# A top-k attention stream on one core: transposes in two PSUM banks, products of the first batch one head at a time, split down matmuls, and each tile's second removal behind its second maximum

## The chip, the cores and the metric

The kernel runs on one core of a Trainium2 chip. The metric is the device time of one execution in microseconds (us), lower is better. The core has five engines that run at the same time and meet only through semaphores: TensorE (PE) multiplies matrices and transposes, VectorE (DVE), ScalarE (ACT) and GpSimd (POOL) work on tiles, and SyncE (SP) issues DMAs. Every engine executes its own instruction list in order, so an instruction that waits also holds up everything behind it in that list.

## The reference, cut to what matters

Four transformer-like layers (L0 to L3) are applied in turn to x, of 4 batches x 512 tokens x 256 channels in float32. The change touches only the second half of L3: a cross attention in which every query keeps its 16 largest scores, and the gated feed-forward (FFN) behind it.

```
scores = einsum('bqhd,bkhd->bhqk', q, k) / sqrt(D)      # 16 heads, D = 16, 512 x 512 scores for a head
top_s, top_i = top_k(scores, 16)
o = einsum('bhqk,bhqkd->bqhd', softmax(top_s), v gathered at top_i)
x = x + (o @ w_co + b_co) * g_mca
u = (ln(x) * (1 + sc) + sh) @ w_m1 + b_m1               # 2048 columns: a | b
x = x + ((silu(a) * b) @ w_m2 + b_m2) * g_mlp
```

The kernel doesn't gather. VectorE finds the 8 largest scores of a row (max), writes a copy with these replaced by a very low number (match_replace, the first removal), finds the next 8 in the copy, and writes a second copy without those too (the second removal). The exponential of the scores minus the exponential of the second copy is zero everywhere but at the 16 largest, and goes through ordinary matrix products.

## The kernel before, in words

L0, L1, L2 and the windowed self-attention of L3 run first, up to about 2880 us, and are not changed. Then comes `top_layer`, one function for each engine, which is all that the change edits.

**Tiles.** A tile is 128 queries x 512 keys of one head. A batch has 64 tiles (`TILES`), the stream has 4 x 64 = 256. Tile i has the number c = i % 64 in its batch p = i // 64; four neighbouring tiles are four heads of the same queries (`G` = 4), 16 tiles a group of four heads. Every engine walks the same loop over i, and the numbers in the code say in which turn it does what.

**One tile on each engine.**
- PE: `scores(i + 2)` into one of three banks S, once ScalarE has read that bank (`s_free`); `transposes(i - 3)`, four 128x128 transposes of the probabilities `pn` into the one bank T[0], once ScalarE has copied the tile before out of it (`pT_act`); every fourth turn `products`, 16 matmuls that multiply four heads' turned probabilities with their values. The four heads lie in four different 32-column strips of the array and are issued alternately (the loop over r is inside the loop over k). In the trace one matmul in float32 makes two records.
- DVE (`tile`): max of the scores (L2099), then the second removal of tile i - 1 (L2086), then the first removal of tile i (L2104), a small tensor_scalar that gives -max (L2105), and the max of what is left (L2107). A removal makes two records, MATCH_VALUE_LOAD and MATCH_REPLACE8. Only in the first tile of a batch does the second removal of the tile before stand directly behind the maximum that it needs; there the first removal also stands directly behind its own max.
- ACT: exponential of the scores (L912), which waits until POOL has done tile i - 2; the copy of tile i - 3 out of T[0] (L924); exponential of the second copy (L917), which needs the second removal.
- POOL: `difference(i)` (L598), the subtraction of the two.

**Fillers.** Into the gaps of the stream the kernel puts work for neighbouring batches, tied to c. For c = 0 to 14 PE, ACT and DVE make queries, keys and values of batch p + 1. For p >= 1 the output projection and layer norm of batch p - 1 stand at c = 15 to 26. Its FFN follows: the up matmuls from c = 27 to 50; for each of 8 hidden chunks j ScalarE writes a tanh, a scaled copy and a biased copy, and POOL (`gated`) computes (tanh + 1) * copy * other half in three operations (L613, L615, L617), the last chunk in turn c = 51; the down matmuls (`down`, four query blocks in two parts of four matmuls each) stand at c = 52 to 59, the first of them behind a wait for all eight chunks (`hid_ready`), and DVE adds their results at c = 55, 57, 59, 61 (`ffn_added`). Batch 0 has no FFN beside it. Behind the last tile the FFN of batch 3 runs with nothing beside it; this is called the tail here.

**Per group** of 16 tiles ScalarE copies the sums out of bank O (`sums_out`), PE transposes them (`tokens`, into bank A[1]), DVE normalises them (`normalised`).

The order is written out by hand: nothing but the turn numbers in the code and the semaphores decides it.

Of the kernel before, what the change touches and what calls it, by code (L numbers as in the profile page):

```python
# [26 lines left out]
ALU = mybir.AluOpType  # L27
# [60 lines left out]
LEAD = 2  # L88

# [43 lines left out]
def four_layers(nc, ins, out):  # L133
    ctx = ExitStack()
    with ctx:
# [293 lines left out]

        def up_at(n):  # L430

            return 27 + (2 * n + 1) * 3 // 4
# [66 lines left out]
        def _(pool):  # L499
# [90 lines left out]
            def top_layer(L):  # L590
# [17 lines left out]
                def gated(f, j):  # L608
# [10 lines left out]
                for i in range(-TILES - 4, (B + 1) * TILES):  # L619
                    p, c = i // TILES, i % TILES  # L620
                    if c == 22 and p >= 1:
                        rstd_at(L, ffn_ln(p - 1))
                    if c == 60 and 0 <= p + 2 < B:
                        rstd_at(L, query_ln(p + 2))
# [9 lines left out]
                    if c == 62 and p >= 1:  # L634
# [37 lines left out]
        def _(act):  # L672
# [231 lines left out]
            def top_layer(L):  # L904
# [14 lines left out]
                def turned(j):  # L919
# [4 lines left out]
                    act.activation(hT[:, j % 8, :], T[0][:, :], ACT.Copy).then_inc(pT_act.handle, 1)  # L924
# [43 lines left out]
                def filler(p, c):  # L968
                    if p >= 1:
                        if c == 16:  # L970
                            attended(p - 1)
                        if c == 26:
                            ln_out(ffn_ln(p - 1), p - 1, 2)
# [13 lines left out]
                for i in range(-TILES - 4, (B + 1) * TILES):  # L987
# [3 lines left out]
                    if 0 <= i - LAG < B * TILES:  # L991
                        turned(i - LAG)
# [3 lines left out]
                    if i >= 20 and (i - 20) % 16 == 0 and (i - 20) // 16 < B * G:  # L996
                        sums_out((i - 20) // 16)
# [43 lines left out]
        def _(pe):  # L1041
# [455 lines left out]
            def top_layer(L):  # L1497
# [11 lines left out]

                def transposes(j):  # L1510
                    pe.wait_ge(pn_ready.handle, pn_ready.before(L, j + 1))
                    if j:
                        pe.wait_ge(pT_act.handle, pT_act.before(L, j))
                    for k in range(NT):
                        x = pe.transpose(T[0][:, k * P:(k + 1) * P], pn[:, j % 3, k * P:(k + 1) * P], ident[:, :])  # L1515
                    x.then_inc(pT_psum.handle, 1)

                def products(m):
# [6 lines left out]
                    for k in range(NT):  # L1525
                        for r in range(G):
                            x = mm(O[rows(r), t * P:(t + 1) * P], vzs[p % 2][:, k, head(G * (g % 4) + r), :], hT[:, (G * m + r) % 8, k * P:(k + 1) * P],
                                   start=k == 0, stop=k == NT - 1)
                    x.then_inc(pv_done.handle, 1)

                def tokens(g):
                    pe.wait_ge(ou_ready.handle, ou_ready.before(L, g + 1))
                    if g:
                        pe.wait_ge(tok_ready.handle, tok_ready.before(L, g))
# [913 lines left out]
```

## Time and profile before

| | us |
|---|---|
| median of 3 runs | 3857.26 (3850.78 to 3860.19) |
| the profiled execution's own time | 3848.22 |
| its span in the profile | 3846.4 |
| DVE busy over the span | 2031.8 (53%) |
| PE busy over the span | 3421.2 (89%) |
| first max of the stream to the last maximum's removal | 2907.03 to 3759.90 |
| tail, to the end of the span | 3759.90 to 3846.4 |

Busy shares of the whole span mix four layers. What bears on this change is read by stretch: how long a batch of 64 tiles takes, how much of that DVE works, and what clock PE was granted (PEclk 1.00 is the upper of its two levels, 2.4 GHz, and 0.50 the lower, 1.2 GHz). PE's busy time counts records from start to modelled end, also where the array is only partly used.

### The profile page before, as it was taken

To read this page: it belongs to the slowest core of one execution; us is meant where nothing else is said; L and a number is where in the kernel's file an instruction comes from. 1 tells how busy PE (TensorE), PEld (TensorE's weight loads), DVE (VectorE), ACT (ScalarE), POOL (GpSimd) and SP (SyncE) were. 2 spreads that over 40 slices of the span, in tenths; PEclk is the share of its full clock that TensorE was granted. 3 is DMA by queue.
4 is the path that set the end of the run, shared out by engine and by line. 5 is a ranking of instruction groups with operands and counts; after the bars stand their busy time and mean duration, and the time that the engine had idled before them with its cause. 6 is when DMAs were issued, how large, how long until landed. Compare 5 with 4: busy or idle time off the path is not lost.

```text
span 3846.4 us, 44953 instructions
## 1 busy us (share of the span) xinstructions
PE 3421.2 (89%) x16432; PEld 1750.3 (46%) x16432; DVE 2031.8 (53%) x4482; ACT 1584.8 (41%) x2671; POOL 616.9 (16%) x550
## 2 busy tenths in 40 slices
PE   7899898998899998999988998788789999999996
PEld 4333444333555555444344334466564444444444
DVE  3555454562121222466544664144447899898982
ACT  1444444443211121344544444122225567566562
POOL 1000000000000000000000000000003346455464
PEclk8999999998899998899999999787777589888798
DMA  2000000000100001000000000200000000000000
GB/s 91 6 6 1 1 1 6 1 1 30 76 1 5 5 8 72 0 6 6 1 1 1 6 1 1 101 1 0 0 0 12 1 6 1 6 1 6 1 1 11
DMA packets 11417, 46.55 MB, mean 12 GB/s; under 512 B 1376, under 2 KB 5728, under 8 KB 9568
## 3 DMA queue, kind: packets, MB, share of 16 engines
q1 hardware_dynamic: 10656, 42.00, 3.0%
q8 instruction: 114, 1.87, 0.2%
q0 software_dynamic: 576, 2.10, 0.2%
q14 instruction: 71, 0.58, 0.0%
HBM read 42.00 MB, written 2.10 MB: 11 GB/s over the span
## 4 chain that ended last, share of the span: by engine, by line
PE 70%; DVE 11%; ACT 8%; POOL 5%; issue 5%; DMA 1%; another core or an unknown queue 0%; DVEq 0%; SPq 0%; POOLq 0%; ACTq 0%
PE S L1179 13%; PE O L1193 6%; PE A L1697 5%; PE S L1508 4%; ACT pT L739 3%; PE A L1156 3%; PE T L1707 3%; PE S L1431 2%; PE S L1156 2%; PE T L1515 2%; PE T L1290 2%; PE T L1234 2%; DVE tmp L2086 2%; PE T L1280 2%; DVE tmp L2104 2%
## 5 line engine op out<-in xcount | busy, mean ns | idle before, releaser
L739 ACT ACTIVATE pT<-S 128x512 f32<-128x512 f32 x1024 | 558.1, 596 | 921.7 <-PE S L1179 920.6
L1898 DVE TENSOR_REDUCE negmax<-S 128x1 f32<-128x512 f32 x512 | 353.3, 690 | 720.1 <-PE A L1156 569.4
L598 POOL TENSOR_TENSOR pn<-probs 128x512 f32<-128x512 f32 x256 | 325.0, 1273 | 411.1 <-ACT probs L917 404.8
L1179 PE MATMUL S<-W 32*128 32x512 f32 x1024 | 347.2, 659 | 48.9 <-ACT pT L739 47.4
L1179 PE MATMUL S<-stk 32*128 32x512 f32 x1024 | 345.6, 645 | 46.5 <-ACT pT L739 44.8
L1898 DVE TENSOR_REDUCE negmax<-A 128x1 f32<-128x512 f32 x512 | 348.2, 680 | 0.0
L1156 PE MATMUL S<-stk 32*128 32x512 f32 x512 | 306.0, 679 | 12.7 <-DVE negmax L1898 5.5
L1156 PE MATMUL A<-stk 32*128 32x512 f32 x512 | 306.0, 679 | 0.0
L1156 PE MATMUL S<-W 32*128 32x512 f32 x512 | 293.0, 652 | 5.3 <-issue 4.1
L1156 PE MATMUL A<-W 32*128 32x512 f32 x512 | 293.8, 654 | 0.0
L1515 PEld LDWEIGHTS T<-ident,pn 128*128 128x128 f32 x1024 | 128.5, 162 | 247.9 <-issue 170.5
L924 ACT ACTIVATE pT<-T 128x512 f32<-128x512 f32 x256 | 153.0, 598 | 181.8 <-PE T L1515 179.2
L917 ACT ACTIVATE probs<-tmp,nmax 128x512 f32<-128x512 f32 x256 | 184.6, 721 | 68.9 <-DVE tmp L2086 68.8
L2099 DVE MAX8 top<-S 128x8 f32<-128x512 f32 x256 | 175.7, 686 | 70.2 <-PE S L1508 68.8
L1179 PEld LDWEIGHTS S<-W 32*128 32x128 f32 x1024 | 112.1, 188 | 208.0 <-ACT pT L739 118.5
L1179 PEld LDWEIGHTS S<-stk 32*128 32x128 f32 x1024 | 112.3, 184 | 205.9 <-ACT pT L739 129.5
L1515 PE MATMUL T<-ident,pn 128*128 128x128 f32 x1024 | 200.8, 328 | 5.8 <-ACT pT L924 5.8
L1508 PE MATMUL S<-stk 32*128 32x512 f32 x256 | 185.2, 819 | 20.8 <-ACT probs L912 20.0
L912 ACT ACTIVATE probs<-S,nmax 128x512 f32<-128x512 f32 x256 | 176.1, 688 | 46.2 <-POOL pn L598 30.1
L1508 PE MATMUL S<-stk,W 32*128 32x512 f32 x256 | 165.7, 731 | 22.6 <-ACT probs L912 22.0
L542 POOL TENSOR_SCALAR rstd<-mv 128x4 f32<-128x4 f32 x34 | 7.8, 229 | 1074.6 <-DVE mv L1941 1046.6
L2107 DVE MAX8 top<-tmp 128x8 f32<-128x512 f32 x256 | 177.9, 695 | 0.0
(355 smaller groups left out, 5985.1 us busy)
## 6 DMA issues: line engine op xcount, KB each, us to landing
W<-in_w SPq DMA_DIRECT2D x4, 2048.0 KB, 12.9
cx<-in_ctxT SPq DMA_DIRECT2D x12, 512.0 KB, 3.7
W<-in_w SPq DMA_DIRECT2D x1, 4358.0 KB, 14.4
W<-in_w SPq DMA_DIRECT2D x1, 3328.0 KB, 16.5
stk<-in_pw SPq DMA_DIRECT2D x2, 1536.0 KB, 6.6
W<-in_w SPq DMA_DIRECT2D x1, 3072.0 KB, 15.0
stk<-in_pw SPq DMA_DIRECT2D x1, 2304.0 KB, 9.0
x_all<-in_x SPq DMA_DIRECT2D x4, 512.0 KB, 14.7
```

The costliest lines, as they stand in the source:

```text
L598: pool.tensor_tensor(pn[:, i % 3, :], probs[:, i % 2, :], probs2[:, i % 2, :], ALU.subtract).then_inc(pn_ready.handle, 1)
L739: act.activation(hT[:, i % 8, :], S[i % 2][:, :], ACT.Exp, scale=QSC).then_inc(exp_ready.handle, 1)
L912: act.activation(probs[:, i % 2, :], S[i % NS][:, :], ACT.Exp, bias=nmax[:, c:c + 1], scale=QSC).then_inc(s_free.handle, 1)
L917: act.activation(probs2[:, i % 2, :], rest[:, 1, i % 2, :], ACT.Exp, bias=nmax[:, c:c + 1], scale=QSC).then_inc(exp_ready.handle, 1)
L1156: mm(F[i % 2][:, :], q[rows(r), g, t * P:(t + 1) * P], k[rows(r), g, :], start=True, stop=True).then_inc(first_psum.handle, 1)
L1179: mm(S[i % 2][:, :], k[rows(r), g, t * P:(t + 1) * P], q[rows(r), g, :], start=True, stop=True).then_inc(second_psum.handle, 1)
L1193: x = mm(O[rows(r), :], vzs[p % 2][:, t, head(G * (gg % 4) + r), :], hT[:, (G * s + r) % 8, :], start=t == 0, stop=t == NT - 1)
L1508: mm(S[i % NS][:, :], q[rows(r), g, t * P:(t + 1) * P], k[rows(r), g // 2, :], start=True, stop=True).then_inc(scores_ready.handle, 1)
L1515: x = pe.transpose(T[0][:, k * P:(k + 1) * P], pn[:, j % 3, k * P:(k + 1) * P], ident[:, :])
L1697: x = mm(A[i % 2][:, :], W[:, o:o + P], comb[k], start=k == 0, stop=k == 3)
L1898: dve.tensor_reduce(negmax[:, gg % 2, t, row:row + 1], F[i % 2][:, :], AX.X, ALU.max, negate=True).then_inc(max_ready.handle, 1)
L2107: step.did(dve.max(tp[:, 8:16], r1))
```

## The change

The turns of most steps move by one or two, and five things change in kind.

```diff
+SINGLE = TILES
+BACK = 4
+DOWN_AT = {53: (0, 0), 54: (1, 0), 55: (0, 1), 56: (1, 1), 58: (2, 0), 59: (2, 1), 60: (3, 0), 61: (3, 1)}
+ADD_AT = {56: 0, 57: 1, 60: 2, 62: 3}
+        turns = []
+        for i in range(B * TILES + 32):
+            if 0 <= i - LAG < B * TILES:
+                turns.append(("tile", i - LAG))
+            if i >= 24 and (i - 24) % 16 == 0 and (i - 24) // 16 < B * G:
+                turns.append(("group", (i - 24) // 16))
+        TB = [T[0], A[1]]
+        def turn_bank(kind, i):
+            return TB[turn_of[kind, i] % 2]
         def up_at(n):
-            return 27 + (2 * n + 1) * 3 // 4
+            return 28 + (2 * n + 1) * 3 // 4
# POOL, gated
-                    step.did(pool.tensor_scalar(e, e, 1.0, None, ALU.add))
-                    step.wait()
                     step.did(pool.tensor_tensor(e, e, gate_in[:, j % 2, :], ALU.mult))
                     step.wait()
+                    step.did(pool.tensor_tensor(e, e, gate_in[:, j % 2, :], ALU.add))
+                    step.wait()
                     pool.tensor_tensor(hid[:, j, :], ups[j % 2], e, ALU.mult).then_inc(hid_ready.handle, 1)
# ACT
-                    if 0 <= i - LAG < B * TILES:
-                        turned(i - LAG)
+                    if 0 <= i - BACK < B * TILES:
+                        turned(i - BACK)
# PE
+                def bank_free(kind, i):
+                    n = turn_of[kind, i]
+                    if n >= 2:
+                        what, last = turns[n - 2]
+                        r = pT_act if what == "tile" else tok_ready
+                        pe.wait_ge(r.handle, r.before(L, last + 1))
                 def transposes(j):
                     pe.wait_ge(pn_ready.handle, pn_ready.before(L, j + 1))
-                    if j:
-                        pe.wait_ge(pT_act.handle, pT_act.before(L, j))
+                    bank_free("tile", j)
+                    bank = turn_bank("tile", j)
                     ...
+                def one_product(j):
+                    p, g, t, r = j // TILES, j // 16, j % 16 // G, j % G
+                    pe.wait_ge(pT_act.handle, pT_act.before(L, j + 1))
+                    if j % 16 == 0 and g:
+                        pe.wait_ge(ou_ready.handle, ou_ready.before(L, g))
+                    if j % TILES == 0:
+                        pe.wait_ge(v_ready.handle, v_ready.before(L, 2 * p + 2))
+                    for k in range(NT):
+                        x = product(p, g, t, r, k)
+                    if r == G - 1:
+                        x.then_inc(pv_done.handle, 1)
                 def down(f, t, part):
-                    if part == 0:
-                        if t == 0:
-                            pe.wait_ge(hid_ready.handle, hid_ready.at(L, f, NH))
-                        if t >= 2:
-                            pe.wait_ge(ffn_read.handle, ffn_read.at(L, f, t - 1))
+                    if t == 0 and part == 0:
+                        pe.wait_ge(sil_ready.handle, sil_ready.at(L, f, NH))
+                        pe.wait_ge(up_raw.handle, up_raw.at(L, f, NH))
+                        pe.wait_ge(hid_ready.handle, hid_ready.at(L, f, 4))
+                    if t == 0 and part:
+                        pe.wait_ge(hid_ready.handle, hid_ready.at(L, f, NH))
+                    if t >= 2 and part == 0:
+                        pe.wait_ge(ffn_read.handle, ffn_read.at(L, f, t - 1))
                     ...
-                            if c == 27 + h * 3 // 4:
+                            if c == 28 + h * 3 // 4:
                                 up(p - 1, h // 2, h % 2)
-                        if 52 <= c < 60:
-                            down(p - 1, (c - 52) // 2, c % 2)
+                        if c in DOWN_AT:
+                            down(p - 1, *DOWN_AT[c])
-                    if i >= 8 and i % G == 0 and (i - 8) // G < B * 16:
-                        products((i - 8) // G)
-                    if i >= 22 and (i - 22) % 16 == 0 and (i - 22) // 16 < B * G:
-                        tokens((i - 22) // 16)
+                    if 0 <= i - 6 < SINGLE:
+                        one_product(i - 6)
+                    if i >= 9 and i % G == 1 and SINGLE // G <= (i - 9) // G < B * 16:
+                        products((i - 9) // G)
+                    if i >= 24 and (i - 24) % 16 == 0 and (i - 24) // 16 < B * G:
+                        tokens((i - 24) // 16)
# DVE
                 def tile(i):
-                    if c == 0 and i:
-                        second_removal(i - 1)
-                        dve.wait_ge(rest_ready.handle, rest_ready.before(L, i))
+                    if c == 0:
                         step.reset()
                     ...
                     step.did(dve.max(tp[:, 0:8], s[:, :]))
                     first8 = step.n
-                    if c:
-                        second_removal(i - 1)
                     dve.wait_ge(dve_step, first8)
                     step.did(dve.match_replace(r1, tp[:, 0:8], s[:, :], LOWEST))
                     dve.tensor_scalar(nmax[:, c:c + 1], tp[:, 0:1], -QSC, None, ALU.mult).then_inc(max_ready.handle, 1)
                     step.wait()
                     step.did(dve.max(tp[:, 8:16], r1))
                     last8[0] = step.n
+                    second_removal(i)
```

`SINGLE` = 64, so only the first batch's tiles use `one_product`: the four matmuls of one head in every turn, in place of 16 matmuls of four heads in every fourth. Tiles 64 to 255 keep `products`, one turn later. The shifts that are left out above: sums 20 to 22, tokens 22 to 24 and normalised 23 to 25 in their 16-turn cycles; `ln_turn` of the FFN's norm 25 to 26, its two outputs 26 to 27, `applied` 23 to 24; the next batch's statistics at c = 58 and their use at 60 (60 and 61 before); the FFN's adds by `ADD_AT`; POOL's reciprocal root from 22 to 23 and 60 to 59, its output DMA from 62 to 63.

## Rows read from the trace of the kernel before

**Rows 1.** Batches 0-3: stretch, us, busy us of PE, PEld, DVE, ACT, POOL; PEclk; DMA.
```profile
2907.03:3109.96 202.93, 196.88 (x867) 89.10 (x867) 178.74 (x469) 120.89 (x201) 83.78 (x67) 0.64 0.01 3
3109.96:3326.75 216.79, 200.69 (x1113) 99.71 (x1112) 193.51 (x501) 139.80 (x231) 118.18 (x95) 0.90 0.01 3
3326.75:3542.01 215.26, 201.09 (x1113) 99.38 (x1112) 191.44 (x489) 140.07 (x233) 117.53 (x94) 0.90 0.01 3
3542.01:3759.90 217.89, 201.30 (x1068) 99.54 (x1066) 190.37 (x488) 133.62 (x222) 114.21 (x91) 0.83 0.01 3
```

**Rows 2.** The same view within batch 2: c = 2-15, 16-29, 30-50, 51-63.
```profile
3332.88:3370.52 37.64, 37.45 (x217) 17.71 (x216) 37.61 (x101) 30.51 (x51) 17.74 (x14) 1.00 0.01 1
3370.52:3418.21 47.69, 42.24 (x216) 21.68 (x216) 46.33 (x121) 26.95 (x44) 19.09 (x17) 0.75 0.00 1
3418.21:3486.66 68.45, 66.64 (x379) 28.76 (x380) 57.92 (x150) 49.96 (x86) 50.20 (x39) 1.00 0.00 1
3486.66:3542.01 55.35, 48.63 (x257) 27.97 (x258) 44.02 (x107) 29.20 (x49) 27.31 (x22) 0.88 0.00 1
```

**Rows 3.** Timeline of DVE where batch 3 begins: start us, duration us, instruction.
```profile
3540.25 0.69 DVE L2107 MAX8 top<-tmp 128x8 f32<-128x512 f32 x1
3541.05 0.09 DVE L2086 MATCH_VALUE_LOAD tmp<-top,tmp 128x8 f32 x1
...
3542.01 0.70 DVE L2099 MAX8 top<-S 128x8 f32<-128x512 f32 x1 [0.21 <-DVE tmp L2086]
3542.74 0.09 DVE L2104 MATCH_VALUE_LOAD tmp<-top,S 128x8 f32 x1
...
3543.54 0.69 DVE L2107 MAX8 top<-tmp 128x8 f32<-128x512 f32 x1
3544.15 0.68 DVE L2099 MAX8 top<-S 128x8 f32<-128x512 f32 x1
3544.74 0.07 DVE L2086 MATCH_VALUE_LOAD tmp<-top,tmp 128x8 f32 x1
...
3546.79 0.68 DVE L2099 MAX8 top<-S 128x8 f32<-128x512 f32 x1
```

**Rows 4.** Timeline of PE in batch 0: a filler, then the stream alone.
```profile
2941.60 1.03 PE L1572 MATMUL T<-W,cx 128*128 128x256 f32 x4
...
2952.64 2.07 PE L1508 MATMUL S<-stk 32*128 32x512 f32 x2
...
2955.69 1.94 PE L1527 MATMUL O<-pT,vz 128*32 128x128 f32 x32
2957.55 2.07 PE L1508 MATMUL S<-stk 32*128 32x512 f32 x2
```

**Rows 5.** Timeline of PE in the windowed self-attention of L3.
```profile
2817.78 1.92 PE L1449 MATMUL O<-pT,vz 128*32 128x128 f32 x8
2819.62 2.07 PE L1431 MATMUL S<-stk 32*128 32x128 f32 x8
...
2850.49 1.15 PE L1431 MATMUL S<-stk 32*128 32x128 f32 x8
...
2852.16 1.06 PE L1449 MATMUL O<-pT,vz 128*32 128x128 f32 x8
2853.15 1.15 PE L1431 MATMUL S<-stk 32*128 32x128 f32 x8
```

**Rows 6.** Timeline of DVE at the down matmuls of batch 2.
```profile
3506.49 0.70 DVE L2099 MAX8 top<-S 128x8 f32<-128x512 f32 x1 [6.37 <-PE S L1508]
```

**Rows 7.** POOL by line, 2950 to 3800 us: busy us, mean ns, idle before.
```profile
L613 POOL TENSOR_SCALAR W<-W 128x512 f32<-128x512 f32 x27 | 40.3, 1493 | 9.9 <-ACT BB L961 9.8
...
L615 POOL TENSOR_TENSOR W<-W 128x512 f32<-128x512 f32 x26 | 33.0, 1270 | 2.2
```

**Rows 8.** Timeline of PE in the tail: the down matmuls of batch 3.
```profile
3824.34 6.12 PE L1621 MATMUL T<-W,hid 128*128 128x256 f32 x16 [7.37 <-POOL hid L617]
3830.29 3.62 PE L1621 MATMUL A<-W,hid 128*128 128x256 f32 x16
```

More of the change, by code:

```diff
@@ L633, in top_layer @@
                             gated(p - 1, j)
-                    if c == 62 and p >= 1:
+                    if c == 63 and p >= 1:
                         b = p - 1
@@ L923, in turned @@
                         act.wait_ge(pv_done.handle, pv_done.before(L, j // G - 1))
-                    act.activation(hT[:, j % 8, :], T[0][:, :], ACT.Copy).then_inc(pT_act.handle, 1)
+                    act.activation(hT[:, j % 8, :], turn_bank("tile", j)[:, :], ACT.Copy).then_inc(pT_act.handle, 1)
                 def sums_out(g):
@@ L971, in filler @@
                             attended(p - 1)
-                        if c == 26:
+                        if c == 27:
                             ln_out(ffn_ln(p - 1), p - 1, 2)
@@ L985, in filler @@
                             values(p + 1, c // 2 - 5)
-                for i in range(-TILES - 4, (B + 1) * TILES):
+                for i in range(-TILES - 6, (B + 1) * TILES):
                     p, c = i // TILES, i % TILES
@@ L1526, in products @@
                         for r in range(G):
-                            x = mm(O[rows(r), t * P:(t + 1) * P], vzs[p % 2][:, k, head(G * (g % 4) + r), :], hT[:, (G * m + r) % 8, k * P:(k + 1) * P],
-                                   start=k == 0, stop=k == NT - 1)
+                            x = product(p, g, t, r, k)
                     x.then_inc(pv_done.handle, 1)
+                def one_product(j):
[6 more added lines that the diff above has]
+                    for k in range(NT):
+                        x = product(p, g, t, r, k)
+                    if r == G - 1:
+                        x.then_inc(pv_done.handle, 1)
                 def tokens(g):
                     pe.wait_ge(ou_ready.handle, ou_ready.before(L, g + 1))
-                    if g:
-                        pe.wait_ge(tok_ready.handle, tok_ready.before(L, g))
+                    bank_free("group", g)
                     for t in range(NT):
-                        x = pe.transpose(A[1][:, t * P:(t + 1) * P], top_ou[:, g % 2, t * P:(t + 1) * P], ident[:, :])
+                        x = pe.transpose(turn_bank("group", g)[:, t * P:(t + 1) * P], top_ou[:, g % 2, t * P:(t + 1) * P], ident[:, :])
                     x.then_inc(tok_psum.handle, 1)
@@ L1655, in top_layer @@
                 pe.wait_ge(vz2_ready.handle, vz2_ready.before(3, 2))
-                for i in range(-TILES - 4, (B + 1) * TILES):
+                for i in range(-TILES - 6, (B + 1) * TILES):
                     p, c = i // TILES, i % TILES
@@ L2191, in filler @@
                     if 0 <= p + 2 < B:
+                        if c == 58:
+                            stats(p + 2)
                         if c == 60:
-                            stats(p + 2)
-                        if c == 61:
                             applied(query_ln(p + 2), p + 2)
-                for i in range(-TILES - 4, (B + 1) * TILES):
+                for i in range(-TILES - 6, (B + 1) * TILES):
                     p, c = i // TILES, i % TILES
@@ L2200, in top_layer @@
                         tile(i)
-                    elif i == B * TILES:
-                        second_removal(i - 1)
-                    if i >= 23 and (i - 23) % 16 == 0 and (i - 23) // 16 < B * G:
-                        normalised((i - 23) // 16)
+                    if i >= 25 and (i - 25) % 16 == 0 and (i - 25) // 16 < B * G:
+                        normalised((i - 25) // 16)
                     filler(p, c)
```

29 lines of the change are left out of this document (17 added, 12 removed).

## The prediction

> **What bounds the kernel now.** I read the page first: PE is busy for 89% of the span and DVE for 53%, but these mix four layers, and only the last 940 us are edited. So the second view is the busy time by stretch, one row for each batch of 64 tiles [rows 1]. Batches take 202.9, 216.8, 215.3 and 217.9 us, and DVE works 178.7, 193.5, 191.4 and 190.4 us of them: DVE idles only 24.2, 23.3, 23.8 and 27.5 us. PE looks fuller (196.9 to 201.3), but its clock is 0.64 in batch 0. The third view cuts one batch into parts [rows 2]. For c = 2-15 DVE is busy 37.61 of 37.64 us, for c = 16-29 46.33 of 47.69: DVE sets the pace. For c = 30-50 (up matmuls, gating on POOL) it works 57.9 of 68.5, for c = 51-63 (down matmuls) 44.0 of 55.4. Fourth, the timelines. A DVE tile takes 2.64 us from max to max (3544.15 to 3546.79) [rows 3]. In batch 0 without fillers PE is at the lower clock and needs 3.05 us for scores and transposes (2952.64 to 2955.69) and 1.86 for the 16 products of four tiles [rows 4], 3.52 a tile: there PE is the bound. In the down stretch DVE waits 6.37 us at once for scores [rows 6], which stand in PE's queue behind the wait for the last hidden chunk.
>
> **Part 1, the order on DVE.** Work is neither added nor removed, but two neighbours become dependent in every tile. Before, the removal of tile i - 1 lay between the max and the first removal of tile i, and the next max lay between the second maximum and its removal. Where batch 3 begins the old kernel has both new neighbourhoods once [rows 3]. Second maximum to its own removal: 3540.25 to 3541.05, 0.80 us, where an independent instruction follows after 0.61 (3543.54 to 3544.15). Max to its own removal: 3542.01 to 3542.74, 0.73, against 0.59 (3544.15 to 3544.74). The loads take 0.09 in place of 0.07, twice. Together 0.19 + 0.14 + 0.04 = 0.37, so a DVE tile takes 3.01 us, 23.7 us more in a batch. The bounds are 0 (the wait costs nothing) and 0.37; I take 0.37, as these are the same instructions with the same waits. The four batch starts already pay it, and the removed wait and reset: -0.6 each.
>
> The Trainium skill (VectorE: DVE Perf Modes, "The DRAIN you can't avoid") reports that eight chained copies took the same time with a semaphore wait behind each as with one at the end. By it this part would cost nothing; the 0.80 against 0.61 in [rows 3] contradicts it for max and removal.
>
> DVE's need becomes 178.7 + 23.7 - 0.6 = 201.8, then 216.6, 214.5 and 213.5, in sum 846.4 against the 852.9 us that the stream takes now. So nearly all the idle time must vanish for the stream merely to stay equal. What remains of it:
>
> **Part 2, single products in batch 0.** The window attention of L3 has the same PE pattern: scores, four transposes, one head's product. One head's 8 records take 1.84 us at the lower clock (2817.78 to 2819.62) and 0.99 at the upper (2852.16 to 2853.15) [rows 5], as much as four heads' 32 records together (1.86) [rows 4]: the strips no longer overlap. Scores and transposes take 1.67 at the upper clock (2850.49 to 2852.16). A tile is then 1.67 + 0.99 = 2.66 us of PE at the upper clock and 3.05 + 1.84 = 4.89 at the lower, beside DVE's 3.01. So all depends on the clock. In that stage PE starts each of the four batches at the lower clock, rises after 3 to 7 single products and stays there to the end of the scores. Here PE would idle for 0.35 of 3.01 us; I take it that the clock stays up all the same, but for one drop at c = 58 and 60, where DVE's statistics and norm hold the stream. Two or three tiles at 4.89 cost 4 us. For c = 6 to 13 a filler of about 0.95 us comes on top (its group lasts 1.03) [rows 4]: 2.66 + 0.95 = 3.6, over DVE's pace by 0.6, eight times, 4.8. The first tiles wait about 1 for scores. Batch 0: 201.8 + 9.8 = 211.6, against 202.9: +8.7. The gain from the clock (3.52 to 3.01 a tile) is eaten by part 1 on the tiles that ran at 2.64 and by this.
>
> **Part 3, the FFN beside batches 1 to 3.** In c = 30-50 POOL and ACT form a ring over three tiles: exponential, tanh and copy, second exponential, difference, three gating operations, difference. Its pace is seen in 68.45 / 21 = 3.26 us a tile [rows 2]. A 1.493 us tensor_scalar becomes a 1.270 us tensor_tensor [rows 7], -0.22 in each of seven rings, so 66.9 us. DVE's own need there is 57.92 + 21 x 0.37 = 65.7, which leaves it 1.2 idle. The Trainium skill (GPSIMD Engine Reference, 4.1 "Engine selection") holds two-input operations on GpSimd for about twice as slow as VectorE's and one-input ones for near line rate, which would make this exchange a loss; the means in [rows 7] say the reverse, and the forecast uses those.
>
> In c = 51-63 DVE idles 11.3 us [rows 2]. Afterwards the first two down parts need only four chunks, and PE meets the last chunk's wait in turn 55. POOL's gating starts there at about the time when ScalarE may begin tile 54; it takes 3 x 1.27, and the scores of tiles 55 to 57 are already in their banks, 9 us of DVE work. PE then needs 1.8 for a down part and 1.1 for scores before DVE runs out. So the stall hides, even if PE's wait drops its clock; I leave 0.8. What is late next is DVE, busy with the adds. Add 0.6 where the batch begins and 1.4 for c = 16-29, as now. Idle 4.0: batch 1 220.6, batch 2 218.5 (+3.8, +3.2). Batch 3 has no fillers up to c = 14 and bursts of products: PE there goes to 3.52 a tile at the lower clock. Less 0.6 for its start, plus 4 for that: 220.9 (+3.0).
>
> **Part 4, two banks, the later copy, the moved turns.** The copy wait leaves PE's path, but PE isn't the bound at 3.01 and its wait for ScalarE's copy was hidden by the scores; cost and gain nil up to c = 63, 0.8 us in the tail, where transposes and copies alternate. Without that cover the worst is one tile's wait for `normalised`, 0.6 us sixteen times, 10 us, held in the range. Queries, adds, norms and the output DMA (one of each batch, POOL's queue, behind the same add) issue as many instructions as before.
>
> **Part 5, the tail.** Eight gatings at -0.22: -1.8. The first two of eight down parts (16 of 64 records) run before the last chunk; 16 records cost 5.95 at the start (3824.34 to 3830.29), 3.45 later [rows 8]. Between the two, taken 5.5, since PE then doesn't come out of an idle stretch. With 0.8 for the banks -8.1.
>
> **Sum.** 8.7 + 3.8 + 3.2 + 3.0 - 8.1 = +10.6, on the profiled execution's 3848.2 (span 3846.4 and 1.8 around it): 3858.8. The median of the runs shown is 9 us higher, 3857.3, so there: 3868.
>
> **Rivals.** (a) *The idle time vanishes.* If batch 0 keeps its clock and no ring or start is left over, the stream takes DVE's 846.4, -6.5, and the tail -8.1: 3843. For it: DVE is the bound in most parts. Against: POOL's ring at 3.2 a tile is slower than DVE, and PE's 3.6 in c = 6-13. (b) *The dependent neighbours cost nothing.* With DVE at 2.64, batch 0 takes 178.7 + 7.7 + 8 = 194.4, batches 1 to 3 keep about 12 us idle (16 in batch 3): 205.5, 203.4 and 206.4; with the tail 51 us less: 3806. That is where the skill's rule on chained copies leads; rows 3 speak against it. (c) *The clock of batch 0 doesn't hold: slower.* Place: PE in c = 14-63. Price: 4.89 - 3.01 = 1.88 us a tile. It decides when DVE's longer tile lets PE idle enough. In batch 0 PE at the lower clock shows no idle time and yet the clock stays down [rows 4], so fullness alone doesn't raise it; what speaks for the upper one is [rows 5] alone, where PE has no gaps. A drop at each of five interruptions (three normalisations, statistics, norm), five tiles each, is 25 x 1.88 = 47, less the 4 counted: 3911. Down all the time: 94 more, about 3960.
>
> **Chances.** Forecast 0.60, (a) 0.15, (b) 0.05, (c) 0.20, of which a third is the full case. Within the forecast the drops, the ring and the bank wait move it by about 12 us either way. Low end 3838, under (a); high end 3908, nearly the partial case of (c). What a measurement can tell from no change is 0.3%, 11.6 us: below 3845.7 lie (a), (b) and a sliver, 0.22; within it half of the forecast, 0.32; above it 0.46.
>
> **What would show it.** DVE's max-to-max spacing in c = 2-15 of batches 1 and 2: 3.01 right, 2.64 wrong. The load behind L2107's maximum 0.80 after it in every tile. PEclk of batch 0 above 0.9 and 0.99 us for one head's product: part 2; 0.5 there: (c). L613 at 1.27. No DVE wait over 3 us at the down matmuls. Tail near 78 us.

## The result, and the profile after

The changed kernel takes 3899.99 us (median of 4 runs, 3897.98 to 3904.4) where the kernel before takes 3855.52 (4 runs). The ratio is 1.0117, 95% interval 1.0103 to 1.0132: 44.5 us slower. The forecast of 3868 had the sign, but only 10.6 of the 44.5 us. The measured time lies inside the stated range of 3838 to 3908, near its upper end.

The profiled execution took 3901.15 us, 52.9 more than the profiled one before (3848.22, which lies 7.3 us under the median of its four runs). Its batches by the view of busy time by stretch; columns as in [rows 1], which has the same rows of before:

```profile
2911.96:3119.46 207.50, 190.52 (x882) 102.94 (x881) 188.88 (x468) 123.21 (x199) 83.63 (x67) 0.91 0.01 3
3119.46:3351.43 231.97, 208.79 (x1100) 103.57 (x1098) 206.76 (x502) 137.86 (x231) 117.01 (x94) 0.89 0.01 3
3351.43:3586.68 235.25, 213.43 (x1113) 104.75 (x1112) 203.07 (x490) 138.83 (x231) 116.72 (x93) 0.85 0.01 3
3586.68:3818.39 231.71, 208.77 (x1068) 102.15 (x1066) 201.31 (x489) 135.44 (x222) 114.15 (x91) 0.79 0.01 3
3358.12:3400.51 42.39, 39.41 (x245) 19.04 (x234) 40.44 (x101) 30.08 (x51) 19.38 (x16) 1.00 0.01 1
3400.51:3455.56 55.05, 46.05 (x203) 23.20 (x202) 51.90 (x122) 26.27 (x42) 19.18 (x16) 0.63 0.00 1
3455.56:3534.02 78.46, 73.98 (x380) 31.55 (x379) 60.57 (x150) 48.65 (x84) 47.72 (x39) 0.89 0.00 1
3534.02:3586.68 52.66, 47.29 (x256) 27.01 (x255) 43.74 (x106) 29.09 (x48) 26.96 (x21) 0.92 0.00 1
```

The first four rows are the batches: +4.6, +15.2, +20.0 and +13.8 us. The stream starts 4.9 us later (2911.96 against 2907.03), in layers that the change does not touch, and why is open. The tail is 5.5 us shorter (81.0 against 86.5). The last four rows are batch 2 cut as in [rows 2]. c = 2-15 rose by 4.8, to the pace of VectorE's new tile; c = 16-29 by 7.4; c = 30-50 by 10.0; c = 51-63 fell by 2.7. So batch 2 pays most where the up matmuls run, and there VectorE idles 17.9 of 78.5 us: it isn't the bound. Batches 1 and 3 pay 7.7 and 7.8 us in that part, and 7.5 and 8.3 in c = 16-29.

The timeline of VectorE shows the new order in one tile (start us, duration us, instruction), and four of its waits in batch 1:

```profile
3259.95 0.26 DVE L2156 RECIPROCAL rden<-A 128x16 f32<-128x16 f32 x1 [1.52 <-PE A L1576]
3265.27 0.09 DVE L2131 MATCH_VALUE_LOAD tmp<-top,tmp 128x8 f32 x1 [2.48 <-ACT probs L934]
3314.09 0.70 DVE L2142 MAX8 top<-S 128x8 f32<-128x512 f32 x1 [3.51 <-PE S L1525]
3319.77 0.42 DVE L2207 TENSOR_TENSOR res<-T,BB 128x256 f32<-128x256 f32 x1 [2.60 <-PE T L1664]
3606.10 0.69 DVE L2148 MAX8 top<-tmp 128x8 f32<-128x512 f32 x1
...
3606.90 0.09 DVE L2131 MATCH_VALUE_LOAD tmp<-top,tmp 128x8 f32 x1
3607.57 0.69 DVE L2142 MAX8 top<-S 128x8 f32<-128x512 f32 x1
3608.29 0.09 DVE L2145 MATCH_VALUE_LOAD tmp<-top,S 128x8 f32 x1
...
3610.55 0.69 DVE L2142 MAX8 top<-S 128x8 f32<-128x512 f32 x1
```

Max to max is 2.98 us (3607.57 to 3610.55). The load behind the second maximum stands 0.80 after it, the load behind the max 0.72, as the forecast took them from [rows 3] (0.80 and 0.73).

TensorE and ScalarE at c = 41 of batch 1 and TensorE at its down matmuls, by the timeline:

```profile
3255.04 0.66 PE L1540 MATMUL T<-ident,pn 128*128 128x128 f32 x4
3257.51 0.69 ACT L929 ACTIVATE probs<-S,nmax 128x512 f32<-128x512 f32 x1 [2.12 <-POOL pn L615]
3258.10 0.59 ACT L941 ACTIVATE pT<-A 128x512 f32<-128x512 f32 x1
3258.83 1.08 PE L1576 MATMUL A<-ident,x_all 128*128 128x128 f32 x4 [3.14 <-ACT pT L941]
3259.71 3.62 PE L1650 MATMUL T<-xnT,W 128*128 128x512 f32 x4
3263.37 0.69 ACT L982 ACTIVATE W<-T,hbias 128x512 f32<-128x512 f32 x1 [4.68 <-PE T L1650]
...
3314.47 1.89 PE L1664 MATMUL A<-W,hid 128*128 128x256 f32 x8
3316.30 1.12 PE L1525 MATMUL S<-stk,W 32*128 32x512 f32 x2
3317.84 1.89 PE L1664 MATMUL T<-W,hid 128*128 128x256 f32 x8
```

This is the stall that the forecast did not have. `tokens` (L1576, turn 40) takes the bank of the tile before the last, tile 36, and so needs ScalarE's copy of it (L941). With `BACK` = 4 that copy stands in ScalarE's turn 40 too, not 39, behind an exponential (L929) that waits 2.12 us for POOL, which is at its gating. TensorE stands for 3.14 us, its up matmuls (L1650) then come at the lower clock, 3.62 us for four records (at 3253.03 two took 1.02), and ScalarE waits for them 4.68 us, DVE for `tokens` 1.52 and for ScalarE's second exponential 2.48. The tiles c = 41 to 45 last 5.23, 5.35, 5.89, 3.45 and 3.93 us.

### The profile page after: what moved, and what is told of

It is laid out like the page before. It is cut to its first block, busy times and chain, and to the rows that moved or that the text cites. A ratio compares the mean times of both kernels' runs of the same rounds, so it can differ in the third digit from the quotient of the medians.

```text
span 3899.4 us, 44956 instructions
## 1 busy us (share of the span) xinstructions
PE 3448.5 (88%) x16432; PEld 1778.7 (46%) x16432; DVE 2078.1 (53%) x4482; ACT 1585.8 (41%) x2671; POOL 612.3 (16%) x550
## 4 chain that ended last, share of the span: by engine, by line
PE 68%; DVE 15%; ACT 7%; POOL 4%; issue 3%; DMA 1%; another core or an unknown queue 0%; DVEq 0%; SPq 0%; POOLq 0%; ACTq 0%
PE S L1196 13%; PE O L1210 6%; PE A L1742 5%; ACT pT L756 3%; PE A L1173 3%; DVE tmp L2145 3%; PE T L1752 2%; PE S L1448 2%; DVE tmp L2131 2%; PE S L1173 2%; DVE top L2148 2%; DVE top L2142 2%; PE S L1525 2%; PE T L1307 2%; PE T L1251 2%
## 5 line engine op out<-in xcount | busy, mean ns | idle before, releaser
L1196 PE MATMUL S<-stk 32*128 32x512 f32 x1024 | 346.9, 647 | 46.5 <-ACT pT L756 44.7
L1173 PE MATMUL S<-stk 32*128 32x512 f32 x512 | 307.2, 681 | 12.0 <-DVE negmax L1943 5.1
L929 ACT ACTIVATE probs<-S,nmax 128x512 f32<-128x512 f32 x256 | 176.0, 688 | 216.8 <-DVE nmax L2146 167.2
L1525 PE MATMUL S<-stk 32*128 32x512 f32 x256 | 157.9, 708 | 20.1 <-ACT probs L929 18.8
L2145 DVE MATCH_REPLACE8 tmp<-top,S 128x512 f32<-128x512 f32 x256 | 174.0, 680 | 0.0
L2131 DVE MATCH_REPLACE8 tmp<-top,tmp 128x512 f32<-128x512 f32 x256 | 173.0, 676 | 0.3 <-issue 0.3
L1210 PE MATMUL O<-pT,stk 128*32 128x512 f32 x1024 | 147.2, 649 | 2.3 <-ACT pT L756 2.3
```

Of the source, the lines that this page charges most:

```text
L1173: mm(F[i % 2][:, :], q[rows(r), g, t * P:(t + 1) * P], k[rows(r), g, :], start=True, stop=True).then_inc(first_psum.handle, 1)
L1196: mm(S[i % 2][:, :], k[rows(r), g, t * P:(t + 1) * P], q[rows(r), g, :], start=True, stop=True).then_inc(second_psum.handle, 1)
L1210: x = mm(O[rows(r), :], vzs[p % 2][:, t, head(G * (gg % 4) + r), :], hT[:, (G * s + r) % 8, :], start=t == 0, stop=t == NT - 1)
L1525: mm(S[i % NS][:, :], q[rows(r), g, t * P:(t + 1) * P], k[rows(r), g // 2, :], start=True, stop=True).then_inc(scores_ready.handle, 1)
L2131: dve.match_replace(rest[:, 1, i % 2, :], top[:, i % 2, 8:16], rest[:, 0, i % 2, :], LOWEST).then_inc(rest_ready.handle, 1)
L2145: step.did(dve.match_replace(r1, tp[:, 0:8], s[:, :], LOWEST))
```

## The experiments

Each median below is set against the kernel before, timed again beside it: 3858.12 us (e1 to e4), 3856.87 (e5 to e8), 3854.86 (e9 to e11) and 3857.11 (e12). Two kernels of different groups are compared by their distances to it.

**e1: the changed kernel with VectorE's old order.**

```diff
-                    if c == 0:
+                    if c == 0 and i:
+                        second_removal(i - 1)
                         ...
+                    if c:
+                        second_removal(i - 1)
                     dve.wait_ge(dve_step, first8)
                     ...
-                    second_removal(i)
```

> The changed kernel, with only VectorE's order put back: the second removal of tile i - 1 between the max and the first removal of tile i. Theory O (the two dependent neighbours cost 0.34 us in every tile on which VectorE is the bound): tiles go back from 2.98 to 2.64 us; c = 2-29 of batches 1 and 2 give back 28 x 0.34 = 9.5 each, batch 3 and the rest some 9 each, batch 0 about 14, in all some 45 us: ratio to the kernel before 0.998 to 1.003. Rival R (the losses are turns of PE, ScalarE and VectorE that now wait for each other, and VectorE's order hardly matters): only some 15 us come back, ratio 1.007 to 1.010.

3879.7 us (6 runs), ratio 1.0057, 1.004 to 1.0073: 23 us less than the changed kernel, and still 22 over the kernel before. Half of the loss is not the order. The ratio falls between the ranges of the two theories, so neither is right by itself: the stall at c = 41 to 43 stays, with 7.65, 4.11 and 7.12 us in batch 1. The six runs scatter over 25 us, and the profiled one (3865.98) is the lowest.

**e2: the kernel before with the new order alone** (the same lines, the other way round).

> The kernel before, with only the second removal moved directly behind its own maximum. Theory O: +0.34 us on the tiles that ran at 2.64, about 150 of 256, less what ScalarE gains by getting the second copy earlier: +35 to +45 us, ratio 1.009 to 1.012, max-to-max spacing 2.98. Rival R: PE at the lower clock and POOL's ring hide it, +0 to +12 us, ratio 1.000 to 1.003.

3896.35 us (6 runs), ratio 1.01, 1.0083 to 1.0117: 38 us slower. The order alone costs nearly what the whole change does. From the profile (execution of 3877.51 us, the lowest of its runs) batch 0:

```profile
2908.40:3112.80 204.40, 194.97 (x862) 87.91 (x861) 188.69 (x469) 121.44 (x199) 82.99 (x67) 0.64 0.01 3
```

The clock is 0.64 as before, and only 1.5 us were added, less than batch 0 varies by itself (in e9 and e11, which leave it as before, it takes 205.2): there the slower TensorE hides the longer tile. Batches 1 to 3 take 226.7, 220.8 and 228.7.

**e3: the changed kernel with the copy one turn earlier**, `BACK = 4` to `BACK = 3`, as before the change.

> The changed kernel with ScalarE's copy of a turned tile in turn i - 3 again (BACK = 3), both banks kept. Theory T (with the copy at i - 4, the transposes of a group of sums, which now share the two banks, wait for a copy that ScalarE makes in the same turn; this is what the 5.2, 5.4 and 5.9 us tiles at c = 41 to 43 are, and 8.7 us at c = 41 of batch 0): these tiles go back to about 3.6, 3.0 and 3.0, 8 us in each of batches 1 to 3 and 5 in batch 0: -25 us, ratio about 1.005. Rival: then ScalarE waits for PE's transposes of the same turn in every tile, and nothing or less is gained, ratio 1.011 or more.

3874.05 us (5 runs), ratio 1.004, 1.0026 to 1.0054: 29 us less by one constant. Batches 0 to 3 take 211.3, 221.7, 221.3 and 221.3. By stretch, c = 30-50 of batches 1 and 2:

```profile
3227.08:3291.19 64.11, 63.24 (x354) 27.18 (x347) 60.45 (x150) 47.04 (x80) 47.51 (x39) 1.00 0.00 1
3448.99:3516.30 67.31, 66.45 (x375) 29.14 (x375) 60.43 (x150) 48.08 (x82) 47.61 (x39) 0.97 0.00 1
```

In place of 72.3 and 78.5 us, and the clock of batch 2's stretch is 0.97 in place of 0.89. The tile c = 41 takes 3.60 in place of 5.23, c = 42 to 44 take 2.99 each; over the five tiles from c = 41 that is 8.3 us less in batch 1, 9.1 in batch 2 and 7.6 in batch 3. The gain expected in batch 0 did not come: its tile c = 41 still takes 8.47 us, c = 57 takes 8.61 in place of 6.10, and the batch is 3.8 us longer; the tail is 3.0 us longer too (84.0). So the later copy gains a little there and loses over 34 in batches 1 to 3. The two banks by themselves, with the copy in its old turn, do not stall the up matmuls.

**e4: the changed kernel with the adds one turn later**, `ADD_AT = {57: 0, 58: 1, 61: 2, 63: 3}`.

> The changed kernel with the four FFN adds of VectorE at c = 57, 58, 61, 63 in place of 56, 57, 60, 62. Theory M (an add one turn behind its down part makes VectorE wait 2.6 us for PE, which is a turn of 3.4 us behind; before, it was two turns): -4 to -6 us in each of batches 1 to 3, ratio 1.007 to 1.009. Rival: PE with 1.9 us of down part in a turn is the bound there anyway, so the wait only moves to the next scores: ratio 1.011 to 1.012.

3892.32 us (4 runs), ratio 1.0087, 1.007 to 1.0104: about 10 us less. c = 51-63 take 54.8, 49.5 and 49.4 in place of 56.6, 52.7 and 52.5. In the timeline above the add L2207 waited 2.60 us for its down matmuls (L1664, to 3319.7): `ADD_AT` puts an add one turn behind its second down part, where the kernel before leaves two.

**e5: the changed kernel with four heads' products throughout**, `SINGLE = 0`.

> The changed kernel with SINGLE = 0: batch 0 again multiplies four heads in every fourth turn. Theory C (one head a turn keeps PE's clock up; the granted clock of batch 0 was 0.64 before and 0.91 with it, but at VectorE's new 2.98 us a tile that buys little): the clock of batch 0 falls to about 0.64 and the batch takes 204 to 212 us in place of 207.5, ratio 1.010 to 1.013. Rival (the higher clock is worth its 3.5 - 3.0 us on each of 50 tiles also here): batch 0 takes 25 us more, ratio 1.018.

3896.27 us (4 runs), ratio 1.0098, 1.0082 to 1.0115. With a tile of 2.98 us the single products gain nothing, and the kernel is 5 us faster without them: batch 0 is 203.0 without and 207.5 with them.

**e6: the kernel before with the single products alone** (`one_product(i - 5)` for i < 64).

> The kernel before, with only the first batch's products one head a turn (tile j in turn j + 5). Theory C: at VectorE's old 2.64 us a tile the clock stays up for most of c = 14-63 and the batch takes 190 to 196 us in place of 202.9, -7 to -12 us, ratio 0.997 to 0.998. Rival K (PE at 2.66 us a tile has no slack, gaps drop the clock and tiles then take 4.89): batch 0 takes 210 us or more, ratio 1.002 or more.

3842.14 us (9 runs), ratio 0.996, 0.9948 to 0.9972: 15 us faster. Batch 0:

```profile
2911.58:3100.68 189.10, 184.09 (x889) 100.12 (x889) 176.95 (x469) 126.89 (x201) 83.69 (x67) 0.95 0.01 4
```

189.1 in place of 202.9 us at a clock of 0.95 in place of 0.64. The clock effect of part 2 is real. With VectorE's tile at 2.64 it is worth 13.8 us against the profiled batch before, and 15 by the medians.

**e7 and e8: the changed kernel with the old order and `BACK = 3`**, in e7 with e4's adds too.

> The changed kernel with three things put back or moved: VectorE's old order, ScalarE's copy at i - 3, the adds at c = 57, 58, 61, 63. What stays new: single products, two banks, the split down matmuls, the gating without tensor_scalar. If the losses add up by stretch (old order: tiles of 2.64; copy: 8 us at c = 41-45; adds: 3 us a batch), the batches take 195, 209, 210 and 211 us and the run 3815 to 3830 us, ratio 0.989 to 0.993, under both kernels. Rival: with VectorE faster, PE's turns of 3.4 us at the down matmuls and POOL's ring bind, and no more than the sum of the two single gains is had: 3852, ratio 0.999.

> As the one before, but the adds at c = 56, 57, 60, 62 as in the changed kernel. If a late add is worth 3 us a batch also with the old order, 8 to 10 us more than that one; the rival, that with the old order VectorE meets the adds later and the margin matters less: within 3 us of it.

e7: 3853.76 us (10 runs, 3827.45 to 3876.62), ratio 0.9991, 0.9969 to 1.0012. e8: 3856.66 (10 runs, 3854.33 to 3862.65), ratio 1.0002, 0.9992 to 1.0011. The 3815 to 3830 expected of e7 were reached by single runs (3827.45, the profiled one, and 3830.05) and not by the median. The adds' later turn is worth 2.9 us between the two, as the rival said, and that is within the scatter of e7. With the old order and the old copy, the rest of the change is worth nothing, though e6, e9 and e11 show gains in its parts. Two stretches of e8 in batch 1, c = 0-1 and c = 16-29:

```profile
3115.94:3124.94 9.00, 9.00 (x30) 5.37 (x29) 5.54 (x13) 3.31 (x6) 2.53 (x2) 0.50 0.01 2
3171.14:3221.74 50.60, 44.74 (x222) 24.03 (x222) 47.47 (x120) 28.26 (x47) 21.10 (x18) 0.72 0.04 11
```

The start of batch 1 is wholly at the lower clock, with TensorE busy all the time. And in batch 0 the tiles c = 25, 41 and 57 take 9.34, 9.47 and 6.83 us; in e6, where a group is handed over two turns earlier, c = 23, 39 and 55 take 5.31, 3.26 and 3.25. That led to e12. Why e7 scatters over 49 us stays open.

**e9: the kernel before with split down matmuls** (turns 52 to 55 and 57 to 60, so that every add stays two turns behind its second part; the output DMA moves to c = 63).

```diff
+DOWN_AT = {52: (0, 0), 53: (1, 0), 54: (0, 1), 55: (1, 1), 57: (2, 0), 58: (2, 1), 59: (3, 0), 60: (3, 1)}
+ADD_AT = {56: 0, 57: 1, 60: 2, 62: 3}
```

> The kernel before with only the split of the down matmuls: parts at c = 52 (0,0), 53 (1,0), 54 (0,1), 55 (1,1), 57, 58, 59, 60, the waits as in the changed kernel, adds at c = 56, 57, 60, 62, so that every add stands two turns behind its part, and the output DMA at c = 63. Theory S (the stall at the down matmuls goes, as forecast, if the adds keep two turns of distance): c = 51-63 falls from 61, 55, 55 us to 53, 50, 49, the tail by 4 to 6 us, -18 to -24 us, ratio 0.994 to 0.995. Rival (PE is the bound there, the stall only spreads): -5 us, from the tail alone, ratio 0.9985.

3838.17 us (4 runs), ratio 0.9956, 0.9941 to 0.9972: 17 us faster. That is just short of the 18 to 24 expected. In the profiled execution, the slowest of the four by 9 us, batch 1's c = 51-63 fall from 61.3 to 55.3 and batch 2's from 55.4 to 52.3, the tail from 86.5 to 82.1, while batch 3 takes 227.9.

**e10: the kernel before with single products, split down matmuls and the new gating**, old order, old bank, old turns.

> The kernel before with the single products of batch 0, the split down matmuls with adds two turns behind, and the gating without tensor_scalar; VectorE's order, the one bank, ScalarE's copy at i - 3 and all other turns as before. If the parts add: -15 (single, as measured), -20 (split), -6 (gating) = -41 us, ratio 0.989 to 0.990. Rival (the gains overlap in the same stretches): -25 us, ratio 0.9935.

3816.11 us (4 runs, 3814.52 to 3817.7), ratio 0.99, 0.9885 to 0.9916: 39 us faster than before, 83 faster than the changed kernel. All four batches by stretch:

```profile
2910.95:3100.01 189.06, 184.04 (x889) 100.06 (x889) 176.93 (x468) 126.89 (x201) 83.70 (x67) 0.95 0.01 4
3100.01:3311.72 211.71, 199.76 (x1092) 99.98 (x1091) 193.74 (x502) 139.03 (x232) 115.91 (x94) 0.93 0.01 4
3311.72:3516.77 205.05, 194.78 (x1113) 97.26 (x1112) 190.18 (x489) 139.71 (x232) 115.59 (x93) 0.93 0.01 4
3516.77:3734.10 217.33, 204.84 (x1068) 100.56 (x1066) 191.00 (x488) 133.19 (x222) 112.64 (x91) 0.81 0.01 3
```

Batches of [rows 1]: 202.93, 216.79, 215.26 and 217.89; the tail is 78.5 in place of 86.5. The three parts add up: 15 + 17 + 7 (e11) are 39. From e8 this kernel differs only in the bank, the turns moved with it and the adds' distance, and by the medians it is 38.5 us faster; in the profiled executions 18.1 of it lie in batch 0 and 16.5 in batch 1, where e8 has its hand-overs and its lower clock. Of the 18.1 the three tiles of the hand-over make 13.8 (9.34 + 9.47 + 6.83 against 5.31 + 3.25 + 3.26 at c = 23, 39 and 55). Which of the moved turns costs what beyond that is open.

**e11: the kernel before with the new gating alone** (tanh * g, then + g, in place of + 1, then * g).

> The kernel before with only POOL's gating as tanh * g + g, two tensor_tensor in place of tensor_scalar and tensor_tensor. By the trace (1.270 against 1.493 us): 7 rings x 0.22 in three batches and 8 x 0.22 in the tail, -6 us, ratio 0.998 to 0.999. Rival (one-input operations are the cheaper ones, as the Trainium skill's GPSIMD Engine Reference, 4.1 Engine selection, has it): slower, or no change, ratio 1.000 or more.

3847.86 us (10 runs), ratio 0.9977, 0.9967 to 0.9987: 7 us faster. The stretch c = 30-50 of batches 1 to 3 takes 63.5, 67.5 and 63.5 us where it took 64.6, 68.5 and 64.5, about 1 us less each. The tail, which was to gain 1.8, takes 88.1 in this execution, 1.6 more. So where the other half of the 7 us lies is open.

**e12: e3, and in batch 0 the single products one turn and the copy of the sums two turns earlier.**

```diff
-                    if 0 <= i - 6 < SINGLE:
-                        one_product(i - 6)
+                    if 0 <= i - 5 < SINGLE:
+                        one_product(i - 5)
+                    if i >= 20 and (i - 20) % 16 == 0 and (i - 20) // 16 < G:
+                        sums_out((i - 20) // 16)
-                    if i >= 22 and (i - 22) % 16 == 0 and (i - 22) // 16 < B * G:
+                    if i >= 22 and (i - 22) % 16 == 0 and G <= (i - 22) // 16 < B * G:
```

> The changed kernel with BACK = 3 (3874 us, batch 0 211.3 us), and in batch 0 alone each single product one turn earlier (turn i - 5) and ScalarE's copy of the sums two turns earlier (turn 20 of its 16-turn cycle, where the kernel before has it). Theory H (hand-over): the tiles c = 25, 41 and 57 of batch 0 take 5.04, 8.47 and 8.61 us because the next group's first single product waits 1.88, 3.42 and 2.70 us for the copy of the sums (bank O), and behind the two longer waits PE's records come at the lower clock. Then these three tiles go to 3.0 to 3.6 us, batch 0 takes 199 us (12 less), its mean granted clock is over 0.93, batches 1 to 3 stay within 2 us, and the time is 3862, ratio to before 1.001. Rival D: with a VectorE tile of 2.98 us TensorE idles 0.3 us in every tile, and this alone lets the clock fall somewhere in the batch, whatever stands at the hand-over: batch 0 stays at 208 us or more with a clock under 0.92, and the time at 3871 or more. Rival W: the wait only moves to the transposes of the sums (tokens): tiles c = 24 to 26 and 40 to 42 keep 3 us or more over VectorE's pace.

3869.29 us (10 runs, 3864.56 to 3878.59), ratio 1.0037, 1.0023 to 1.005. The place was right, the gain was given back. The wait in question, on TensorE in the changed kernel (timeline):

```profile
3033.47 1.88 PE L1545 MATMUL O<-pT,vz 128*32 128x128 f32 x8 [3.41 <-ACT x_all L948]
3035.28 2.07 PE L1525 MATMUL S<-stk 32*128 32x512 f32 x2
...
3086.93 1.88 PE L1545 MATMUL O<-pT,vz 128*32 128x128 f32 x8 [3.41 <-ACT x_all L948]
```

The first single product of a group stands in turn 22, as does the copy of the last group's sums (L948), so TensorE waits 3.41 us for it, and what follows comes at the lower clock (scores 2.07 in place of 1.12 us). At c = 25 the same wait is 1.43 us, and there the product keeps the upper clock (1.03 us for its 8 records). The tiles c = 41 and 57 take 8.70 and 6.10. In e12 that wait is 0.43 and the three tiles take 3.62, 3.61 and 3.61. Batch 0 and the two first stretches of batch 1 in e12:

```profile
2913.48:3114.72 201.24, 186.94 (x878) 99.87 (x877) 188.86 (x469) 124.02 (x199) 83.78 (x67) 0.93 0.01 3
3114.72:3125.55 10.83, 10.83 (x36) 6.48 (x36) 6.57 (x17) 3.57 (x6) 2.53 (x2) 0.50 0.01 3
3125.55:3173.55 48.00, 47.57 (x230) 23.30 (x228) 40.69 (x102) 31.74 (x53) 18.80 (x15) 0.89 0.03 11
```

Batch 0 is 10.1 us shorter than in e3. But here the clock fell at the end of batch 0 and did not come back until batch 1 was on its way: c = 0-15 of batch 1 take 58.8 us where e3 takes 49.1. By the medians 3.7 us are left of the gain. So the theory of the hand-over held for its tiles and batch 0, its total of 3862 did not. Under rival D the clock would have fallen within the batch for the idle time in each tile alone; in the 42 tiles from c = 16 to 57 it stayed at the upper level. Rival W fell with the three tiles. At the end of batch 0 TensorE waits for scores in both, 2.61 us in e3 and 1.99 in e12. In e3 its records are at the upper clock again about 4 us later, before batch 1 starts; in e12 they stay at the lower one for some 33 us, to 3136, though TensorE is busy nearly all the time. Why they differ is open.

## Why the prediction was right or wrong

**Part 1 had the tile right.** Tile 2.98 forecast as 3.01, spacings 0.80 and 0.72 forecast as 0.80 and 0.73. Rival (b), that the dependent neighbours cost nothing, fell with e2. By the rule on the wait in the Trainium skill (VectorE: DVE Perf Modes, "The DRAIN you can't avoid") e2 would have been within 0.3% of before; it is 38 us slower, and the measurement decides for these instructions.

**Part 2 had the mechanism right, and one place wrong.** The clock of batch 0 rose from 0.64 to 0.91, and e6 shows that the single products do it. The forecast put the only drops at c = 58 and 60 (4.72 and 5.30 us, 4.1 over pace in sum; 4 had been counted). The costly ones are at the hand-over between groups: 5.7 + 3.1 us over pace at c = 41 and 57. The 4.8 us for TensorE at c = 6 to 13 were too much: c = 2-15 take 44.2, 2.4 over 14 tiles of 2.985. So batch 0 came to 207.5 where 211.6 was forecast, from other terms. Of rival (c) a part happened, two drops of one to two tiles each, not five of five; the stream never stayed down.

**Part 3 had the gating step right, the ring near, and two waits wrong.** The ring's 66.9 us compare with 64.1, 67.3 and 66.8 in batches 1 to 3 of e3. The forecast took the pace from batch 2 alone; in batches 1 and 3 the kernel before needs 64.6 and 64.5 us for the same tiles, not 68.45, and e11 gains 1.0 there, not 1.5. So that the numbers come near is in part luck. The gating step itself measures what was taken, by POOL's groups by line in the changed kernel from 3005 to 3860 us (busy us, mean ns, idle before):

```profile
L615 POOL TENSOR_TENSOR pn<-probs 128x512 f32<-128x512 f32 x227 | 291.1, 1285 | 418.3 <-ACT probs L934 307.4 <-PE A L1540 63.7 <-PE T L1540 45.5
L630 POOL TENSOR_TENSOR W<-W 128x512 f32<-128x512 f32 x27 | 34.4, 1275 | 10.3 <-ACT BB L978 10.3
```

1.275 us against the 1.270 of the forecast. The Trainium skill (GPSIMD Engine Reference, 4.1 "Engine selection") would have made this exchange a loss; e11 alone is 7 us faster. The first wait that was missed is the adds' (one turn behind their matmuls, e4: 10 us); the forecast's line "no DVE wait over 3 us at the down matmuls" failed with the 3.51 at 3314.09. The second is in c = 16-29, forecast at 46.33 + 14 x 0.37 + 1.4 = 52.9 us, 54.0 and 55.1 measured in batches 1 and 2, 58.2 in batch 3. There VectorE's additions and norms got longer, by VectorE's groups by shape (the changed kernel, 3168 to 3223 us):

```profile
L2176 DVE TENSOR_SCALAR xn<-x_all,mv,rstd 128x256 f32<-128x256 f32 x4 | 2.4, 662 | 0.0
L2200 DVE TENSOR_TENSOR x_all<-x_all,res 128x512 f32<-128x512 f32 x2 | 3.3, 1636 | 0.1
```

and in the kernel before, the same two (3154 to 3201 us):

```profile
L2134 DVE TENSOR_SCALAR xn<-x_all,mv,rstd 128x256 f32<-128x256 f32 x4 | 1.4, 403 | 0.0
L2158 DVE TENSOR_TENSOR x_all<-x_all,res 128x512 f32<-128x512 f32 x2 | 1.4, 692 | 0.1
```

The same addition takes 1636 ns in place of 692. e2, which has only the new order, has the same 54.4 in this part, so the order brings it: the instructions now fall in the time of POOL's difference. The changed kernel's own timeline has the addition in both places, behind the start of a difference in batch 1 and ahead of one in batch 3:

```profile
3182.06 1.55 POOL L615 TENSOR_TENSOR pn<-probs 128x512 f32<-128x512 f32 x1 [1.71 <-ACT probs L934]
3182.52 1.64 DVE L2200 TENSOR_TENSOR x_all<-x_all,res 128x512 f32<-128x512 f32 x1
...
3654.58 0.69 DVE L2200 TENSOR_TENSOR x_all<-x_all,res 128x512 f32<-128x512 f32 x1
3654.81 1.58 POOL L615 TENSOR_TENSOR pn<-probs 128x512 f32<-128x512 f32 x1 [1.23 <-PE T L1540]
```

The addition takes 1.64 us where a difference began before it and 0.69 where one began behind it. The difference takes 1.55 and 1.58 us in place of 1.27: at both starts VectorE has an instruction with two inputs under way (in the first case L2198, from 3181.79). So the two slow each other; no run measured what this costs in the whole.

**Part 4 is the step that failed.** "Cost and gain nil up to c = 63", at worst 10 us: e3 measures 29 us for the copy's turn alone, and the step from e10 to e8 another 38.5 us for the bank, the moved turns and the adds' distance together. The premise was that TensorE's wait for the copy was hidden by the scores. That was read from the kernel before, where `transposes` waits for a copy made a turn earlier. With `BACK` = 4 the order of ScalarE's list decides, and the copy that `tokens` needs stands behind an exponential that waits for POOL. The forecast had the wait for `normalised` in view (0.6 us) and not the one for the copy, nor that a stalled TensorE resumes at the lower clock and hands the stall on to ScalarE and VectorE: 3.14 us of wait became 8.3 us of longer tiles. The same reading would have found the hand-over of batch 0: two steps in the same turn on two engines, one of which waits for the other.

**Part 5 was near.** -5.5 in place of -8.1. The down matmuls of the tail in the changed kernel (timeline of TensorE):

```profile
3875.61 1.97 PE L1664 MATMUL T<-W,hid 128*128 128x256 f32 x8 [0.84 <-ACT W L983]
3877.42 1.89 PE L1664 MATMUL A<-W,hid 128*128 128x256 f32 x8
3881.45 3.34 PE L1664 MATMUL T<-W,hid 128*128 128x256 f32 x8 [2.14 <-POOL hid L634]
```

The first two parts run ahead of the last chunk as forecast, but the last chunk is waited for all the same (2.14 us), and behind it 8 records take 3.34 us where those of the first part took 1.97. In e10, with one bank, the tail is 78.5, close to the 78.4 of the forecast but not by its terms: the 0.8 for the banks is missing, and e11 alone shows no gain in the tail.

**The sum.** With the copy in its old turn (e3) batches 1 to 3 take 221.7, 221.3 and 221.3 against a forecast of 220.6, 218.5 and 220.9, batch 0 211.3 against 211.6, and the time is 16 us over before against a forecast of 10.6. The changed kernel is 29 above that. That e3 comes so near is in part luck, because the forecast had nothing for the moved turns and their hand-overs either.

The runs give an account without a remainder. From before to e10 the three useful parts bring -39 us. From e10 to e8 the bank, the moved turns and the adds' distance bring +38.5. From e8 to the changed kernel the order and the copy's turn bring +44.7. How these last split depends on which comes first: the order costs 16 with the old copy (e8 to e3) and 23 with the new one (e1 to the changed kernel); the copy's turn costs 22 with the old order (e8 to e1) and 29 with the new. In the kernel before, the order costs 38. The parts are not independent: the single products too gain 15 at the old tile and nothing at the new one.

The measured 3900 lies inside the range, but the range does not earn it. Its upper end of 3908 stood there for the partial case of rival (c), and it held 10 us for Part 4, for a wait on `normalised` that is not the one that came. The time landed there by a stall that neither names.

## What to carry to other kernels

When a step is moved by a turn in a hand-written order, read what stands ahead of it in its engine's own list in the new turn and what that waits for; then ask which other engine needs the step's result in the same turn. Two steps of one turn on two engines where one waits for the other are a stall, and a stall of TensorE also costs clock behind it. Put an instruction that uses a result directly behind its producer only if the engine is not the bound; independent work between them was worth 38 us in the kernel before, and 16 to 23 in the changed one. And take a change of many parts apart: three of its parts were worth 39 us together, hidden under moved turns that cost as much and under an order and a copy that cost 45.

## What was unexpected of the hardware

- Single-head products, which fill a quarter of the columns of the array one after another, hold the granted clock at 0.95 in batch 0 where products of four heads in their own strips leave it at 0.64 (e6 against before), with TensorE busy 184.1 of 189.1 us and 196.9 of 202.9. A stream that never stands is not enough for the upper level: by the trace TensorE is busy for 9.00 of 9.00 us in e8 and 10.83 of 10.83 in e12, at 0.50.
- A VectorE addition of 128x512 took 1.64 us in place of 0.69 where it started during GpSimd's subtraction, and a tensor_scalar of 128x256 0.66 in place of 0.40. Max and match_replace kept their times beside it (0.69 and 0.68 from 3256.16 to 3258 in the changed kernel).
- On GpSimd a tensor_tensor of 128x512 (1.27 us) is faster than a tensor_scalar of the same size (1.49, [rows 7]).
